# A decoder layer on one core: reordered fetches, pointer operands in the norms, and the second low-rank product three blocks behind

## The diff under test

It does six things. (1) At the start the fetches are put in another order and the queries' weights and the decays go to another queue, ScalarE makes the convolution's tanh before it copies the queries, TensorE makes 14 dummy transposes while it waits, and the gate projection goes before the first scores. (2) The addition of the output bias goes on GpSimd from block 3 to the start of a stage. (3) The `memset` of epsilon in the norms goes away; scalars are given as pointer operands, one instruction per half. (4) The group norm's mean and variance are made at other places between the blocks, and in the first sequence later by one unit. (5) `LAG` is 3, not 2, with the shrinks that are left put behind the last block. (6) Small moves of the decayed scores on VectorE and of the scores on TensorE in block 4.

```diff
-LAG = 2
+LAG = 3
...
@@ sync @@
-            sp.dma_start(vec_sb[:], vec).then_inc(sem["w_vec"], 16)
             sp.dma_start(wssm_sb[:], wssm).then_inc(sem["w_ssm"], 16)
-            attention_weight(0, "w_q")
+            sp.dma_start(vec_sb[:], vec).then_inc(sem["w_vec"], 16)
             sp.dma_start(xT_sb[:], xT[0]).then_inc(sem["x_in"], 16)
             attention_weight(1, "w_k")
+            sp.dma_start(wdt_sb[:], wdt).then_inc(sem["w_dt"], 16)
             attention_weight(2, "w_v")
-            sp.dma_start(wdt_sb[:], wdt).then_inc(sem["w_dt"], 16)
...
+            for t in range(2):
+                sp.dma_start(gamma_c[:, t:t + 1], ...).then_inc(sem["w_decay"], 16)
...
@@ gpsimd, stage @@
             if b is not None:
+                need(pool, "am_ready", fb, 1)
+                bias(b)
                 need(pool, "dt_step", b, 4)
...
-                        if n == 3:
-                            bias(b)
...
@@ scalar @@
+            act.dma_start(ctx_sb[:], ctxT[0]).then_inc(sem["ctx_in"], 16)
             act.dma_start(gamma_b[:], gamma.partition_broadcast(P)).then_inc(sem["w_gamma"], 16)
-            act.dma_start(ctx_sb[:], ctxT[0]).then_inc(sem["ctx_in"], 16)
-            for t in range(2):
-                act.dma_start(gamma_c[:, t:t + 1], ...).then_inc(sem["w_decay"], 16)
+            act.dma_start(wattn_sb[:, 0], wattn[:, 0:2 * H]...).then_inc(sem["w_q"], 16)
...
                 conv_input(b)
+                conv_tanh(b)
                 queries(b)
                 act.wait_ge(sem["dve_const"], 5)
-                conv_tanh(b)
...
@@ tensor, first @@
                 pe.transpose(xf[0][:, 0, 0:P], ident[:], ident[:]).then_inc(sem["eye_filled"], 1)
+                for _ in range(14):
+                    pe.transpose(xf[1][:, 0, 0:P], ident[:], ident[:])
                 pe.wait_ge(sem["w_ssm"], 16)
...
                 rates(b)
-                scores(b, 0)
                 pe.wait_ge(sem["w_g"], 16)
                 project_to(acc, wg).then_inc(sem["head_filled"], 1)
+                scores(b, 0)
                 chunk_state(b)
...
@@ tensor, stage @@
+                    hidden(fb, n, ...)
                     if b is not None and n == 4:
                         scores(b, 3)
                         values(b, 2)
-                    hidden(fb, n, ...)
+                    if b is not None and n == 5:
+                        group_mean(b)
...
                     if n >= LAG:
                         shrink(fb, n - LAG + (n == len(MAIN) - 1))
-                        if b is None and MAIN[n - LAG][1] == 1:
+                        if b is None and MAIN[n - 2][1] == 1:
...
                         if n == 5:
-                            group_mean(b)
-                        if n == 6:
                             group_var(b)
...
-                shrink(fb, len(MAIN) - 1)
+                for n in range(len(MAIN) - LAG + 1, len(MAIN)):
+                    shrink(fb, n)
...
@@ vector, norm_stats @@
-                need(dve, ready, b, n + 2)
-                dve.memset(ve_[:], EPS).then_inc(sem[ready], 1)
                 for t in range(NT):
+                    need(dve, ready, b, n + 1 + t)
                     dve.bn_aggr(mv_[:, t], st_[:, t]).then_inc(sem[ready], 1)
-                need(dve, ready, b, n + 5)
-                dve.tensor_tensor(ve_[:], mv_[:, :, 1], ve_[:], ALU.add).then_inc(sem[ready], 1)
+                need(dve, ready, b, n + 4)
+                dve.tensor_scalar(ve_[:], mv_[:, :, 1], EPS, None, ALU.add).then_inc(sem[ready], 1)
@@ vector, norm_shift @@
-                dve.scalar_tensor_tensor(nm_[:], mv_[:, :, 0], -1.0, rs_[:], ALU.mult, ALU.mult).then_inc(sem[done], 1)
+                for t in range(NT):
+                    dve.tensor_scalar(nm_[:, t:t + 1], mv_[:, t, 0:1], rs_[:, t:t + 1], -1.0, ALU.mult, ALU.mult
+                                      ).then_inc(sem[done], 1)
@@ vector, group_mean @@
-                dve.tensor_tensor(gavg[:], means + geps, ALU.add)
-                dve.tensor_tensor(gdev[:], gmv[:, :, 0], gavg[:, :, 0], ALU.subtract)
-                dve.tensor_tensor(gsq[:], gdev[:], gdev[:], ALU.mult)
+                dve.tensor_tensor(gdev[:], gmv[:, :, 0], means[:, :, 0], ALU.subtract)
+                dve.tensor_copy(gavg[:], means)
+                for t in range(2):
+                    dve.tensor_scalar(gsq[:, t:t + 1], gdev[:, t:t + 1], gdev[:, t:t + 1], None, ALU.mult)
...
@@ vector, stage @@
-                    if b is not None and n in (3, 4):
-                        decayed(b, 2 * n - 2)
-                        decayed(b, 2 * n - 1)
+                    if b is not None and n == 3:
+                        decayed(b, 4)
+                        decayed(b, 5)
...
                         scan(b, units[0])
+                    if b is not None and n == 4:
+                        decayed(b, 6)
+                        decayed(b, 7)
+                    if b is not None and n == 5:
+                        group_mean(b)
+                    if b is not None and n == 6:
+                        group_var(b)
                     last = n == 11
...
-                        if n == 5:
-                            group_mean(b)
-                        if n == 6:
-                            group_var(b)
```

More of the change, by code:

```diff
@@ L60 @@
     q_ready=2, qm_ready=2, qd_ready=1, k_ready=2, gate_lin=2, gate_tanh=1, gate_ready=1, v_ready=4, kd_ready=1,
-    kv_ready=1, sc_ready=8, av_done=4, gn_step=12, gn_pow=1, ro_lin=2, ro_ready=1, xb_ready=1,
-    r1_ready=7, r1_pow=1, r1_shift=1, r2_shift=1, x1_ready=2, z_tanh=1, r2_ready=9, r2_pow=1, x2_ready=2, x2T_ready=2,
+    kv_ready=1, sc_ready=8, av_done=4, gn_step=15, gn_pow=1, ro_lin=2, ro_ready=1, xb_ready=1,
+    r1_ready=6, r1_pow=1, r1_shift=2, r2_shift=2, x1_ready=2, z_tanh=1, r2_ready=8, r2_pow=1, x2_ready=2, x2T_ready=2,
     lg_ready=1, lg_exp=1, rt_step=19,
@@ L68 @@
     th_ready=14, s_ready=14, q3_ready=14, xs_ready=7, xsum_ready=7, xs_used=14,
-    r3_shift=1, a2_ready=3, down_done=2, r3_ready=8, r3_pow=1, y_ready=2,
+    r3_shift=2, a2_ready=3, down_done=2, r3_ready=7, r3_pow=1, y_ready=2,
 )
@@ L416, in attention_weight @@
                              ).then_inc(sem[name], 16)
+            sp.dma_start(wssm_sb[:], wssm).then_inc(sem["w_ssm"], 16)
             sp.dma_start(vec_sb[:], vec).then_inc(sem["w_vec"], 16)
-            sp.dma_start(wssm_sb[:], wssm).then_inc(sem["w_ssm"], 16)
-            attention_weight(0, "w_q")
             sp.dma_start(xT_sb[:], xT[0]).then_inc(sem["x_in"], 16)
             attention_weight(1, "w_k")
+            sp.dma_start(wdt_sb[:], wdt).then_inc(sem["w_dt"], 16)
             attention_weight(2, "w_v")
-            sp.dma_start(wdt_sb[:], wdt).then_inc(sem["w_dt"], 16)
             for name in GIVEN:
@@ L430, in _ @@
             attention_weight(4, "w_o")
+            for t in range(2):
+                sp.dma_start(gamma_c[:, t:t + 1], bass.AP(tensor=gamma.tensor, offset=t * GH, ap=[[1, GH], [0, DH], [1, 1]])
+                             ).then_inc(sem["w_decay"], 16)
             sp.dma_start(wroute_sb[:], wroute).then_inc(sem["w_route"], 16)
@@ L670, in first @@
                         root(b, gvar, grs, "gn_step", 9, "gn_pow")
-                    if i == 7:
+                    if i == 9:
                         gated(b)
-                    if i == 11:
-                        root(b, ve, rs, "r1_ready", 7, "r1_pow")
+                    if i == 12:
+                        root(b, ve, rs, "r1_ready", 6, "r1_pow")
                     if i in LOW_POOL:
                         split_low(*LOW_POOL[i])
-                root(b, ve, rs, "r2_ready", 9, "r2_pow")
+                root(b, ve, rs, "r2_ready", 8, "r2_pow")
             def stage(b, fb, nb):
                 if fb > 0 and b is None:
-                    root(fb - 1, ve3, rs3, "r3_ready", 8, "r3_pow")
+                    root(fb - 1, ve3, rs3, "r3_ready", 7, "r3_pow")
                 if b is not None:
+                    need(pool, "am_ready", fb, 1)
+                    bias(b)
                     need(pool, "dt_step", b, 4)
@@ L724, in stage @@
                     if b is not None and n == 13:
-                        root(b, ve, rs, "r2_ready", 9, "r2_pow")
+                        root(b, ve, rs, "r2_ready", 8, "r2_pow")
                 if b is None:
-                    root(fb, ve3, rs3, "r3_ready", 8, "r3_pow")
+                    root(fb, ve3, rs3, "r3_ready", 7, "r3_pow")
             pool.wait_ge(pc, CONSTS)
@@ L854, in normed @@
             def normed(b, src, dst, ready, done):
-                need(act, ready, b, 1)
+                need(act, ready, b, 2)
                 for t in range(NT):
@@ L931, in norm_lin @@
             def norm_lin(b):
-                need(act, "gn_step", b, 12)
+                need(act, "gn_step", b, 15)
                 for t in range(2):
@@ L975, in first @@
                         fetch(2)
-                    if i == 7:
+                    if i == 8:
```

(60 more changed lines are left out.)

3 lines of the change are left out of this document (1 added, 2 removed).

## The program it belongs to

```python
# 1 retention: 16 heads of 16, decay mask, group norm over a head, gate
scores = einsum('bhnd,bhmd->bhnm', q, k) * dmask
ret    = einsum('bhnm,bhmv->bhnv', scores, v)
norm   = (ret - mean) * rsqrt(var + EPS) * gn_w + gn_b
x = layernorm(x + (silu(x @ wg + bg) * norm) @ wo + bo)
# 2 selective scan over ctx (128 wide -> 256 channels, 16 states), gated by x
u     = silu(conv(in_proj_w @ ctx) + conv_b)
dt_lo, Bm, Cm = split(x_proj_w @ u)
delta = softplus(dt_proj_w @ dt_lo + dt_proj_b)
state = state * exp(delta * A) + delta * u * Bm      # 256 steps
x = layernorm(x + (sum(state * Cm) + D * u) * silu(x))
# 3 feed-forward with two of eight low-rank experts per token
x1, x3 = x @ W1.T + lora1, x @ W3.T + lora3
h  = silu(x1) * x3
out += (h @ W2.T + lora2(h)) * rw
x = layernorm(x + out)
```

## The kernel as it stood

| what | before |
|---|---|
| median of 3 runs (lowest to highest) | 420.9 us (419.09 to 423.35) |
| profiled execution: its own time / its span | 422.0 us / 420.2 us |
| mean granted TensorE clock | 0.976 |
| TensorE matmuls busy | 379.9 us, 90% of the span |
| VectorE busy | 301.6 us, 72% |
| GpSimd busy | 217.1 us, 52% |
| ScalarE busy | 187.9 us, 45% |
| instructions | 7116 |

### Profiler output for the unedited kernel

How to read it: one execution, slowest core, us unless ns; L and a number is a source line. 1 busy time by engine, 2 the same in 40 slices (tenths; PEclk the granted TensorE clock), 3 DMA queues, 4 the chain that set the end, 5 groups by cost and what they waited for, 6 DMA issues and landing times.

```text
span 420.2 us, 7116 instructions
## 1 busy us (share of the span) xinstructions
PE 379.9 (90%) x2553; PEld 326.2 (78%) x2553; DVE 301.6 (72%) x623; ACT 187.9 (45%) x439; POOL 217.1 (52%) x226
## 2 busy tenths in 40 slices
PE   4989789899998999899898999899879998999993
PEld 3666579668787998678787998587779897899982
DVE  4647888677687995869859975879769976842224
ACT  2568587577323533577124434684324442411110
POOL 6247689006585973008896862018985841132031
PEclk9969789999999999999998999999999999999998
DMA  6565822220103222030112230030131200000000
GB/s 174 177 261 159 326 81 100 76 103 27 24 29 101 98 78 78 10 129 27 51 54 100 77 137 25 13 117 27 52 100 51 77 25 0 2 27 0 2 1 25
DMA packets 15203, 31.75 MB, mean 76 GB/s; under 512 B 2360, under 2 KB 3648, under 8 KB 15040
## 3 DMA queue, kind: packets, MB, share of 16 engines
q1 hardware_dynamic: 13984, 29.42, 20.5%
q10 hardware_dynamic: 1184, 1.88, 1.4%
HBM read 28.01 MB, written 3.28 MB: 74 GB/s over the span
## 4 chain that ended last, share of the span: by engine, by line
PE 42%; DVE 8%; POOL 6%; issue 5%; ACT 3%; POOLq 0%; DVEq 0%; ACTq 0%
PE xf L1103 16%; PE a2p L1103 9%; PE gen L1103 7%; PE ret L1103 6%; PE acc L1103 4%; POOL ring L604 2%; DVE cv L1700 1%; POOL xn_sb L632 1%; POOL ring L594 1%; DVE ring L1807 1%; DVE work L2136 1%; DVE ring L1794 1%; POOL work L715 1%; DVE gen L1794 1%; POOL rs L638 1%
## 5 line engine op out<-in xcount | busy, mean ns | idle before, releaser
L1103 PE MATMUL xf<-am,wsplit 128*128 128x256 f32 x600 | 83.1, 289 | 0.0
L1103 PEld LDWEIGHTS xf<-am,wsplit 128*128 128x128 f32 x600 | 75.8, 190 | 1.9 <-issue 1.0
L594 POOL TENSOR_TENSOR ring<-cv,brow 128x512 f32<-128x512 f32 x48 | 65.5, 1373 | 4.2 <-PE acc L1103 2.9
L1103 PE MATMUL a2p<-work,wff_sb 128*128 128x256 f32 x224 | 59.3, 387 | 1.8 <-POOL work L715 1.8
L715 POOL TENSOR_TENSOR work<-work,ratioT 128x256 f32<-128x256 f32 x28 | 21.4, 764 | 56.6 <-DVE work L2065 56.6
L761 ACT ACTIVATE decay<-dt_w,nega 128x255 f32<-128x255 f32 x80 | 36.1, 507 | 32.4 <-DVE ring L1794 25.4
L1017 ACT ACTIVATE fth<-xf 128x256 f32<-128x256 f32 x50 | 18.8, 376 | 68.5 <-PE xf L1103 68.5
L1103 PEld LDWEIGHTS a2p<-work,wff_sb 128*128 128x128 f32 x224 | 39.1, 192 | 7.0 <-POOL work L715 3.1
L1103 PE MATMUL xf<-x2s,wsplit 128*128 128x256 f32 x300 | 42.5, 291 | 1.5 <-ACT ratioT L1049 0.9
L1103 PE MATMUL acc<-ident,ring 128*128 128x128 f32 x256 | 38.7, 284 | 4.7 <-POOL ring L647 2.6
L604 POOL TENSOR_TENSOR ring<-ring,crow 128x512 f32<-128x512 f32 x24 | 30.7, 1279 | 21.9 <-DVE ring L1794 11.4
(11 more groups left out here) (261 smaller groups left out, 753.4 us busy)
## 6 DMA issues: line engine op xcount, KB each, us to landing
brow<-bc_dram SPq DMA_DIRECT2D x24, 256.0 KB, 3.5
crow<-bc_dram SPq DMA_DIRECT2D x24, 256.0 KB, 3.3
work<-in_wsp SPq DMA_DIRECT2D x2, 896.0 KB, 8.9
wff_sb<-in_wff SPq DMA_DIRECT2D x2, 896.0 KB, 5.8
am<-bc_dram SPq DMA_DIRECT2D x1, 1536.0 KB, 8.2
wattn_sb<-in_wattn SPq DMA_DIRECT2D x5, 256.0 KB, 7.3
xT_sb<-in_xT SPq DMA_DIRECT2D x4, 256.0 KB, 5.1
xn_sb<-in_x SPq DMA_DIRECT2D x4, 256.0 KB, 3.3
```

What stands on the lines that cost most here:

```text
L594: pool.tensor_tensor(ring[:, i % RING], du[:, j].unsqueeze(1).broadcast_to([P, UN, S]), brow[:, c % 2], ALU.mult).then_inc(sem["drive_read ...
L1103: return pe.matmul(o, l, r, skip_group_check=True, **kw)
```

## Measured

Change in run time: -2.9%.

The changed kernel takes 408.35 us (median of 4 runs, 407.48 to 410.16) against 420.16 us before (419.09 to 423.35): a ratio of 0.9712, 95% interval 0.9648 to 0.9776. The profiled execution took 407.48 us, its span is 405.7 us; the one before had 420.2 us. It is the fastest of its four, and the profiled one before one of the slower, so the two traces differ by 14.5 us, 2.7 us more than the medians.

A forecast was written before the change was run, and what follows sets the result against it. TensorE was taken to bound the kernel, busy 379.9 of 420.2 us, leaving 40 us of gaps. Start 3, stages 5.5 and lag 0.5 us, together 9, gave 412 us, range 405.5 to 418.5.

The forecast's parts named there:

- The start: Before the first scan: earlier fetches, transposes, tanh and gate projection moved; terms sum to 3.6 us, counted as 3.
- The tanh: At the start, on ScalarE: put before the copy of the queries, it should come 1.6 us forward.
- the gate projection: At the start, 3.78 us on TensorE before the transposed drive: moved ahead of the scores it fills a wait, about 1 us.
- The transposes: At the start: 14 dummy transposes keep TensorE busy; with operands fetched first, context product and its start gain about 1 us.
- The bias addition: In stages with a scan: 2.15 us of GpSimd moved to the idle stage start; at most 6.5 us, counted 5.5 for three.
- waits for the squared deviations: TensorE's three waits, 5.1 us: claimed to be the bias's lateness seen from the other end, so not added to it.
- The operand forms: In the norms, made shorter: a few tenths of a us, but more, smaller instructions; counted as none.
- Lag and end: Third block of lag takes the short waits on the product with the ratio, and one at the end: 0.5 us.
- The other side: Second norm about 2 us later at three seams, early gain lost: about 424 us; chance 0.05 of slower by over 1%.

## Looking back

### Why the prediction was right

The forecast was 412 us, 405.5 to 418.5; measured were 408.35 us. **The main cause** is that TensorE, which bounds the kernel, lost waits at the head of the program, in the first sequence's scan and in the middle of each stage: between the two traces, 14.5 us apart, it is idle for 31.2 us instead of 40.3, and busy for 5.4 us less, because less of its work ran at half clock or in the slow beginning (mean granted clock 0.987 against 0.976). With the whole start put back alone the kernel took 413.0 us, with the bias addition put back on GpSimd in block 3 alone 411.2 us, with a lag of two blocks alone 409.3 us; by the traces these parts are worth 3.6, 3.9 and 1.5 us. Of the other 5.5 us, 2.6 lie in how the same start ran in the trace before (a run of 422.0 us against the median of 420.16); the rest, 1.9 in the first pass and 0.9 in the stages, fits the operand forms (below), which were not tried alone, and in the stages the small moves too.

That the total came near is in part luck: the bias addition was counted 1.6 us too high, and start, lag and operand forms too low.

**The start was counted as 3 us; it was 6.25 between the two traces, 3.6 with only the order undone (4.7 by the medians).** This is a term that was mis-sized. The tanh came forward by 2.4 us, not 1.6. The larger miss is the gate projection, counted as "about 1 us" for the wait that it fills. Undone alone it moved the first scan by 2.9 us, because behind that wait of 0.94 us the granted clock fell to 0.72 and then 0.50 (1.2 GHz), and the projection took 3.78 us instead of 1.97. The prediction named the row with 3.78 us and did not ask why the projection took so long. The rest of the 6.25, 2.6 us, is the same order in another run: the keys' products took 3.04 us instead of 1.89, and the clock fell earlier.

**The transposes were counted at half of one product, 1 us in all with the earlier fetch; they are worth 2.5.** Without them the first scan starts 2.5 us later and the kernel takes 410.7 us: not the context product matters but the two behind it, 3.78 and 2.96 us instead of 1.99 and 1.89, which stand before the product that the scan needs. The Trainium skill, "TensorE: Matmul & The Clock Gate", section "Part 1: The HAM clock gate", says that the low clock is the default and that activity releases it; the trace agrees, with 1.99 against 3.78 us for the same eight instructions.

**The bias addition was counted as 5.5 us in the three stages; it is 3.9.** Put back alone it lengthened them by 1.23, 1.36 and 1.33 us, less than the 2.15 us that the chain of waits showed for it, though the addition took 2.20, 1.28 and 1.27 us there. The stages did become 5.6 us shorter, but 0.8 of these belong to the lag and 0.9 to what was counted at nothing.

**That TensorE's 5.1 us of waits for the squared deviations were the same lateness as the bias did not hold.** With the gate projection and the bias addition moved in the kernel before and nothing else, the three waits stayed at 1.7 us each, and the three stages together took 271.5 us as before (271.6). Before the squares stands VectorE's deviation from the mean, which took 1.05 us for two elements a partition. In the changed form it takes 0.15 us, and with the group norm put back at its old places the wait is 0.8 us: about half of it was this instruction. Two limits stood in each stage, and each kept most of the gain away as long as it was there: with all else changed and the bias put back, only 1.7 of the 5.6 us are left. Not to add the two was right all the same. The new places between the blocks are worth nothing: with the old ones put back alone the stages stayed within 0.1 us and the kernel took 407.0 us.

**The operand forms were counted at nothing, "a few tenths" against more instructions.** The three instructions that scale the group norm took 2.5 us in the first sequence and 0.8 in pointer operands, and TensorE's wait of 1.80 us for the product that came behind them is gone; this fits the 1.9 us by which the first pass is shorter, at a mean clock of 0.93 in both. The traces show it as rows; the forms were not put back alone.

**Lag and end were counted as 0.5 us; they are 1.5,** half of it in the last stage, where the wait of 0.46 us for GpSimd's last product is gone, and the other half spread over the three stages.

**The other side did not come.** The second norm at the seams is no later, and the early gain is kept: with the start put back, all lengths behind the first scan stayed within 0.2 us.

**What stays open.** The steps of the first sequence, put back one unit, gave 407.6 us, 0.65 us above a kernel on the same chip that differs from the changed one only in the group norm's places, so they explain at most that much of the first pass. The small moves of the decayed scores and the scores were not tried alone. The kernel before with the whole start, the bias and the group norm's new places took 411.9 us against 421.8; with the gate projection and the bias alone 418.6 against 419.2, so the parts do not pay singly. That waits cause the falls of the clock is read from their place, not tried alone.

### What to carry to other kernels

A wait of the bounding matrix engine costs its own length and sometimes more at half clock behind it: here the products behind a wait of 0.94 us took 2.6 us longer, while another fall cost its stage next to nothing. When an instruction group looks dear, look at the wait before it and at the clock before taking its duration for its price. Put work that is ready into such waits, or dummy work where none is. Waits of several engines in the same stretch may be one lateness or several limits behind one another: follow each back to the instruction that ended it, undo each cause alone to see its price, and expect that removing one may show little until the others are gone. A tiny instruction is not free for being tiny: look at its duration in the trace, next to what the neighbouring engine does.

### What the runs showed of the hardware

The granted clock fell behind waits of 0.94 us (gate projection put back), 1.70 us (before, stage 2) and 1.79 us (bias put back), but not behind each such wait: of the three waits of 1.7 us before, and of the two of 1.79 us with the bias put back, only stage 2's had a fall. The same kernel differs between runs, and its time goes with the clock: before had 417.58 us at a mean clock of 0.985 and 423.76 at 0.969.

The clock's record does not show the slow beginning: in the first 16 us of every trace it stands at 1.00, also where eight products took 3.78 us that take 1.99 elsewhere. Durations decide there.

An instruction of VectorE on two elements a partition took 2.51 us in the changed kernel, and ended with GpSimd's:

```profile
58.31 2.51 DVE L1851 TENSOR_SCALAR ve<-mv 128x2 f32<-128x2 f32 x1
```

```profile
59.52 1.26 POOL L649 TENSOR_TENSOR ring<-ring,am 128x512 f32<-128x512 f32 x1
```

Elsewhere it takes 0.17 to 0.52 us. The deviation from the mean (1.04 us, 222.62 to 223.66 in the kernel before) and the two instructions of the group norm's scale (1.09 and 1.19 us, to 54.08 and 55.30) likewise ended within 0.03 us of a GpSimd instruction, at 223.64, 54.05 and 55.28 us. In the changed kernel none of these was held so: gscale's two instructions ran at 46.73 to 47.07 us, inside one of GpSimd's from 46.66 to 47.80. The Trainium skill, "SBUF — State Buffer", section "SBUF: two separate sides", says that the pair of ports that VectorE and GpSimd share is an exclusive lock for a whole instruction, which a VectorE instruction needs when it has two SBUF inputs or runs in a 2-port mode; the ends, such as 60.82 and 60.78 us, fit that, no run here tried it alone.
